# Graph network with two gathered layers and a dense mean: degrees summed by ScalarE and TensorE, weights grown in PSUM, the last two row groups interleaved

### What is the reference?

```python
# relational layers (2): weights of relations from 8 bases
W = einsum('rb,bio->rio', coeff[l], basis[l])
msg = einsum('ni,rio->rno', h, W)[etype, src] * norm
h = segment_sum(msg, dst, 2500) + bias[l]          # relu after the first
...
x = layernorm(x + h)
# mean layers (3): here edge_index = (src, dst) is read as dst = src, src = dst
h = x @ W_in + b_in
deg = maximum(segment_sum(ones, dst, n), 1.0)
for l in range(3):
    agg = segment_sum(h[src], dst, n) / deg
    h = relu(agg @ W_agg[l] + h @ W_self[l] + b_hid[l])
out = layernorm(x + h @ W_out + b_out)
```

### What was edited?

1. The degrees: blocks of 125 rows by 500 columns are loaded five at a time, ScalarE casts each of the 100 blocks from bytes to bf16, and TensorE multiplies it with a matrix of ones, adding 20 blocks of one column range in a PSUM bank. DVE makes the ones once, and takes maximum and reciprocal as before.
2. The relations' weights that DVE sums from eight bases (48 operations for layer 0, 64 for layer 1) have their partial sums in PSUM (banks 1 and 5); the last of eight operations writes to SBUF.
3. The last two groups: the group before the last takes its post steps 11 to 13 between the last group's apply matmuls; the last group's post has a bank of its own, and the half products stand between its steps. The DVE scaling, the ScalarE casts and the conversions are put in another order.

```diff
-            for k in range(10 if l == 0 else 14):
+            for k in range(10 if l == 0 else 14 if g < NW - 2 else 11):
...
+D_LOAD = {418 + 6 * q: q for q in range(JB)}
+D_BLOCK = {}
+for b_ in range(NC * JB):
+    D_BLOCK.setdefault(426 + 6 * b_ // 5, []).append(b_)
+D_SUM = {451 + 24 * c: c for c in range(NC)}
...
+                part = bank[5 if q else 1][:, :].rearrange("p (k o) -> p k o", o=256)
...
                 if b == 0:
-                    e.tensor_scalar(o, bas[l][:, b, :, :], c, None, ALU.mult).then_inc(s_chore, 1)
+                    e.tensor_scalar(part, bas[l][:, b, :, :], c, None, ALU.mult).then_inc(s_chore, 1)
                 else:
-                    e.scalar_tensor_tensor(o, bas[l][:, b, :, :], c, o, ALU.mult, ALU.add).then_inc(s_chore, 1)
+                    e.scalar_tensor_tensor(part if b < 7 else o, bas[l][:, b, :, :], c, part, ALU.mult, ALU.add).then_inc(s_chore, 1)
...
-        def dve_degree(e, j):
-
-            e.wait_ge(s_d8[j % 2], 16 * (j // 2 + 1))
-            if j == 0:
-                e.tensor_copy(rdeg[0:PB, :], D8[0:PB, 0, 0:N]).then_inc(s_dacc, 1)
-            else:
-                e.wait_ge(s_dacc, j)
-                e.tensor_tensor(rdeg[0:PB, :], D8[0:PB, j % 2, 0:N], rdeg[0:PB, :], ALU.add).then_inc(s_dacc, 1)
+        def dve_ones(e):
+
+            e.wait_ge(s_cnt, T)
+            e.memset(Mr[:, 0, :], 1.0).then_inc(s_ones, 1)
...
+                if l == 1 and t == T - 4:
+                    dve_carry1(e, l, NW - 1)
+                if l == 1 and t == T + 1:
+                    for u in range(4):
+                        dve_scale(e, u)
...
+        def act_degree(e, b):
+
+            q = b // 5
+            if b == 0:
+                e.wait_ge(s_cnt, T)
+            if b >= 5:
+                e.wait_ge(s_dpe, b - 4)
+            e.wait_ge(s_d8[q % 2], 16 * (q // 2 + 1))
+            e.copy(Dr[0:PB, b % 5, :], D8[0:PB, q % 2, b % 5 * CH:(b % 5 + 1) * CH]).then_inc(s_dcv, 1)
+
+        def post_bank(g):
+
+            return bank[1 if g < NW - 1 else 0]
...
-        def pe_degree(e, c):
-
-            if c == 0:
-                e.wait_ge(s_dacc, JB)
+        def pe_degree(e, b):
+
+            c, j = divmod(b, JB)
+            if b == 0:
+                e.wait_ge(s_ones, 1)
                 e.wait_ge(s_aw8, NA)
-            if c > 1:
+            if j == 0 and c > 1:
                 e.wait_ge(s_dmax, c - 1)
-            e.matmul(bank[6 + c % 2][:, 0:CH], onef[0:PB, :], rdeg[0:PB, c * CH:(c + 1) * CH], start=True, stop=True).then_inc(s_dsum, 1)
+            e.wait_ge(s_dcv, b + 1)
+            e.matmul(bank[6 + c % 2][:, 0:CH], Mr[0:PB, 0, :], Dr[0:PB, b % 5, :], start=(j == 0), stop=(j == JB - 1)).then_inc(s_dpe, 1)
...
-        def sp_load_degrees(e, j):
-            if j == 0:
+        def sp_load_degrees(e, q):
+
+            c, first = q // 4, q % 4 * 5
+            if q == 0:
                 e.wait_ge(s_ad, 16 * NA)
-            if j > 1:
-                e.wait_ge(s_dacc, j - 1)
-            e.dma_start(D8[0:PB, j % 2, 0:N], Ad[j * PB:(j + 1) * PB, 0:N]).then_inc(s_d8[j % 2], 16)
+            if q > 1:
+                e.wait_ge(s_dcv, 5 * (q - 1))
+            e.dma_start(D8[0:PB, q % 2, 0:N].rearrange("p (j n) -> p j n", n=CH),
+                        Ad[first * PB:(first + 5) * PB, c * CH:(c + 1) * CH].rearrange("(j p) n -> p j n", p=PB)).then_inc(s_d8[q % 2], 16)
...
             for k in range(8):
                 pe_apply(e, 1, last, k)
-            for u in range(HALVES):
-                pe_half(e, u)
+                if k in (1, 4, 7):
+                    pe_post(e, last - 1, (11, 12, 13)[k // 3])
             for k in (11, 12, 13):
                 pe_post(e, last, k)
+                for u in range(2 * (k - 11), 2 * (k - 10)):
+                    pe_half(e, u)
...
+            act_post(e, 1, last - 1, 11)
+            act_post(e, 1, last - 1, 12)
             act_post(e, 1, last, 7)
-            act_block(e, 106)
-            act_block(e, 107)
             act_post(e, 1, last, 9)
-            act_block(e, 108)
-            e.wait_ge(s_sum, 2 * T)
-            e.wait_ge(s_ad, 16 * NA)
-            for n in range(2):
-                convert(e, n, True)
+            act_post(e, 1, last - 1, 13)
             act_post(e, 1, last, 11)
             act_post(e, 1, last, 12)
             act_post(e, 1, last, 13)
-            act_block(e, 109)
-            for n in range(2, NR):
+            for n in range(106, 110):
+                act_block(e, n)
+            e.wait_ge(s_sum, 2 * T)
+            e.wait_ge(s_dpe, NC * JB)
+            for n in range(NR):
                 convert(e, n, True)
...
-            dve_carry1(e, 1, last)
-            for u in range(5):
+            for u in range(4, 8):
                 dve_scale(e, u)
             dve_post(e, 1, last, 9)
-            for u in range(5, 8):
-                dve_scale(e, u)
             dve_post(e, 1, last, 10)
+            dve_post(e, 1, last - 1, 13)
             for u in range(8, 2 * NC):
                 dve_scale(e, u)
```

More of the change, by code:

```diff
@@ L93 @@
 HALVES = 6
-D_LOAD, D_ADD, D_SUM = ({first + by * j: j for j in range(n)} for first, by, n in ((418, 6, JB), (422, 6, JB), (540, 4, NC)))
+D_LOAD = {418 + 6 * q: q for q in range(JB)}
[3 more added lines that the diff above has]
+D_SUM = {451 + 24 * c: c for c in range(NC)}
 A_LOAD = {min(TW * g + 20, T - 1): g for g in range(NW)}
@@ L222, in program @@
         ZA = ZA.rearrange("p s (q c) -> p s q c", c=ZC)
+        Dr = Nr.rearrange("p a b -> p (a b)")[:, 0:5 * CH].rearrange("p (s n) -> p s n", n=CH)
         diag = [v[:, k, h * 128:(h + 1) * 128] for v in (xw, xT) for k in range(2) for h in range(2)]
@@ L263, in program @@
         s_hot, s_cnt, s_aw8, s_ad = (sem("s_" + n) for n in ("hot", "cnt", "aw8", "ad"))
-        s_d8, s_dacc, s_dsum, s_dmax, s_rdeg = ([sem("s_d8_0"), sem("s_d8_1")], sem("s_dacc"), sem("s_dsum"), sem("s_dmax"), sem("s_rdeg"))
+        s_d8 = [sem("s_d8_0"), sem("s_d8_1")]
+        s_ones, s_dcv, s_dpe, s_dmax, s_rdeg = (sem("s_" + n) for n in ("ones", "dcv", "dpe", "dmax", "rdeg"))
         s_a8 = [sem(f"s_a8_{i}") for i in range(NP)]
@@ L417, in dve_weight @@
                 o = W[:, :, r * 256:(r + 1) * 256]
+                part = bank[5 if q else 1][:, :].rearrange("p (k o) -> p k o", o=256)
                 c = cf[:, l * 64 + r * 8 + b:l * 64 + r * 8 + b + 1]
-                if b == 0:
[L420 to L423, removed]
-                    e.tensor_scalar(o, bas[l][:, b, :, :], c, None, ALU.mult).then_inc(s_chore, 1)
-                else:
-                    e.wait_ge(s_chore, i - 1)
-                    e.scalar_tensor_tensor(o, bas[l][:, b, :, :], c, o, ALU.mult, ALU.add).then_inc(s_chore, 1)
+                if i > 1:
+                    e.wait_ge(s_chore, i - 1)
+                if i == 0:
+                    e.wait_ge(s_bas0, 32)
+                if i == 59:
+                    e.wait_ge(s_bas1, 16)
+                if b == 0:
+                    e.tensor_scalar(part, bas[l][:, b, :, :], c, None, ALU.mult).then_inc(s_chore, 1)
+                else:
+                    e.scalar_tensor_tensor(part if b < 7 else o, bas[l][:, b, :, :], c, part, ALU.mult, ALU.add).then_inc(s_chore, 1)
                 return
@@ L457, in dve_counts @@
                 e.tensor_scalar(Nr[:, u % NSL, :], iotN[:, :], bcol[:, u:u + 1], None, ALU.is_equal).then_inc(s_hot, 1)
-        def dve_degree(e, j):
-            e.wait_ge(s_d8[j % 2], 16 * (j // 2 + 1))
-            if j == 0:
-                e.tensor_copy(rdeg[0:PB, :], D8[0:PB, 0, 0:N]).then_inc(s_dacc, 1)
-            else:
-                e.wait_ge(s_dacc, j)
-                e.tensor_tensor(rdeg[0:PB, :], D8[0:PB, j % 2, 0:N], rdeg[0:PB, :], ALU.add).then_inc(s_dacc, 1)
+        def dve_ones(e):
+            e.wait_ge(s_cnt, T)
+            e.memset(Mr[:, 0, :], 1.0).then_inc(s_ones, 1)
         def dve_reciprocal(e, c):
             rc = rdeg[:, c * CH:(c + 1) * CH]
-            e.wait_ge(s_dsum, c + 1)
+            e.wait_ge(s_dpe, JB * (c + 1))
             e.tensor_scalar(rc, bank[6 + c % 2][:, 0:CH], 1.0, None, ALU.max).then_inc(s_dmax, 1)
@@ L479, in dve_low @@
             e.wait_ge(s_put, 2 * g + 2)
-            e.scalar_tensor_tensor(hsP[:, g % NP, 1, :], bank[1][:, 0:256], mask[:, g:g + 1], hsP[:, g % NP, 0, :].bitcast(F32),
+            e.scalar_tensor_tensor(hsP[:, g % NP, 1, :], post_bank(g)[:, 0:256], mask[:, g:g + 1], hsP[:, g % NP, 0, :].bitcast(F32),
                                    ALU.mult, ALU.subtract).then_inc(s_lo0, 1)
@@ L591, in dve_layer @@
                         dve_unit(e, gi, c, mo)
[L592 to L595, removed]
+                    if t == 420:
+                        dve_ones(e)
+                    if t in D_SUM:
+                        dve_reciprocal(e, D_SUM[t])
         def act_diag(e, m_):
@@ L673, in act_post @@
                 e.wait_ge(s_x1t, g + 1)
```

(26 more changed lines are left out.)

### Where does the old version spend its time?

The page is one execution under the profiler, slowest core; times in us unless marked ns, Lnnn a source line. Parts: engine busy times, 40 slices in busy tenths (PEclk is TensorE's granted clock), DMA queues, the critical chain, the costliest instruction groups (busy, mean ns, idle before and its releaser), DMA issues.

```text
span 2042.4 us, 32022 instructions
## 1 busy us (share of the span) xinstructions
PE 1669.1 (82%) x9599; PEld 1396.5 (68%) x9599; DVE 1246.4 (61%) x4064; ACT 426.2 (21%) x941; POOL 1309.6 (64%) x1314
## 2 busy tenths in 40 slices
PE   3687778778778777777898988997777897899997
PEld 2576666667666566566777777776666786677776
DVE  5867765566566555456677677676665865333355
ACT  1101111111111111111322322222111212433332
POOL 5877777777777777477777777777888775300000
PEclk9978999999899999989999999999889999899998
DMA  7333344444444444244444444444444442220011
GB/s 229 89 108 108 111 115 115 119 116 115 118 116 115 118 115 115 80 124 130 129 125 129 130 124 133 127 125 143 128 132 125 122 130 68 65 59 1 5 42 46
DMA packets 134349, 221.63 MB, mean 109 GB/s; under 512 B 66730, under 2 KB 87098, under 8 KB 134174
## 3 DMA queue, kind: packets, MB, share of 16 engines
q0 software_dynamic: 62016, 169.04, 29.5%
q1 hardware_dynamic: 67166, 45.62, 7.8%
q10 hardware_dynamic: 4992, 4.88, 0.8%
HBM read 202.30 MB, written 17.13 MB: 107 GB/s over the span
## 4 chain that ended last, share of the span: by engine, by line
PE 46%; DMA 35%; POOL 9%; issue 6%; DVE 3%; ACT 1%; DVEq 0%; ACTq 0%; SPq 0%; POOLq 0%
DMA RY<-in_x,si 20%; PE bank L858 19%; DMA RY<-H,si 13%; POOL RY L309 9%; PE bank L1042 9%; PE bank L750 7%; PE bank L802 2%; PE bank L1009 2%; PE bank L1056 2%; PE bank L733 1%; DMA RX<-in_basis 1%; PE bank L778 1%; PE bank L781 1%; PE bank L1106 1%; PE bank L717 1%
## 5 line engine op out<-in xcount | busy, mean ns | idle before, releaser
L858 PE MATMUL bank<-RY 128*128 128x128 f32 x5160 | 794.6, 295 | 288.4 <-DMA RY<-in_x,si 163.7
L858 PEld LDWEIGHTS bank<-RY 128*128 128x128 f32 x5160 | 696.8, 201 | 398.3 <-DMA RY<-in_x,si 210.3
L309 POOL DMA_INDIRECT RY<-H,si x645 | 651.4, 1010 | 214.4 <-issue 149.9
L309 POOL DMA_INDIRECT RY<-in_x,si x645 | 631.3, 979 | 212.6 <-issue 137.1
L575 DVE TENSOR_SCALAR RY<-iot,c,wgt 128x128 f32<-128x128 f32 x1290 | 454.6, 358 | 383.1 <-PE bank L858 381.0
L628 ACT CAST RY<-bank 128x320 uint8<-128x320 f32 x215 | 91.4, 425 | 733.9 <-PE bank L733 731.0
L457 DVE TENSOR_SCALAR RY<-iotN,bcol 128x320 bf16<-128x320 f16 x645 | 209.9, 325 | 0.0
L1042 PE MATMUL bank<-Ar,hs 125*128 125x500 f32 x800 | 202.7, 404 | 0.0
L564 DVE TENSOR_TENSOR RY<-RY,bank 128x256 f32 x430 | 179.4, 417 | 23.3 <-issue 12.7
L750 PE MATMUL bank<-RX,RY 128*128 128x256 f32 x704 | 188.0, 396 | 0.7 <-DVE RY L564 0.7
L750 PE MATMUL bank<-RY 128*128 128x256 f32 x704 | 182.1, 385 | 4.5 <-DVE RY L564 4.2
(11 more groups left out here) (130 smaller groups left out, 1288.0 us busy)
## 6 DMA issues: line engine op xcount, KB each, us to landing
RY<-in_x,si POOLq DMA_INDIRECT x645, 2.8
RY<-H,si POOLq DMA_INDIRECT x645, 2.8
Ad<-RY SPq DMA_DIRECT2D x215, 40.0 KB
A<-Ad SPq DMA_DIRECT2D x22, 312.5 KB, 3.3
D<-Ad SPq DMA_DIRECT2D x20, 305.2 KB
RX<-in_basis ACTq DMA_DIRECT2D x2, 2048.0 KB, 30.0
AhG<-Ad SPq DMA_DIRECT2D x6, 610.4 KB
H<-RY SPq DMA_DIRECT2D x22, 128.0 KB
```

Source lines behind the costliest of these rows:

```text
L309: e.indirect_dma_start(G[0:k, n % NG, :], None, table, bass.IndirectOffsetOnAxis(ap=si[0:k, t:t + 1], axis=0)).then_inc(s_land[n % NG], 16)
L858: mm = e.matmul(bank[2 + wg % 3][:, c * 128:(c + 1) * 128], G[0:k, n % NG, c * 128:(c + 1) * 128], S[0:k, n % NSS, :], start=(i == 0), sto ...
```

### How fast was the old version?

| what | value |
|---|---|
| median of three executions | 2042.45 us |
| profiled execution, its span | 2044.95 us, 2042.4 us |
| TensorE matmuls busy | 1669.1 us (82%) |
| DVE busy | 1246.4 us (61%) |
| ScalarE busy | 426.2 us (21%) |
| GpSimd busy | 1309.6 us (64%) |
| mean granted TensorE clock | 0.951 |
| gathers of layer 0 and of layer 1 (line 309) | 645 x 979 ns, 645 x 1010 ns |
| degree additions (line 466) | 19, 2749 to 2771 ns |
| weight operations of DVE in SBUF (line 427) | 98, median 746 and 750 ns |

### What was predicted before the run?

Both graph layers were taken to run at the pace of GpSimd's gathers. From 2042 us, 36 for the degrees and 8 for the tail were subtracted, with zero for the weights, giving 1998 us, range 1984 to 2011.

### What happened to the run time?

New time over old: 0.972, so faster.

The changed kernel takes 1986.28 us (median of four executions, 1984.39 to 1989.04) against 2041.57 us before: ratio 0.972, 95% interval 0.9705 to 0.9736. It is 55 us faster; 44 had been forecast. The profiled execution took 1985.08 us, its span is 1983.3 us.

What follows compares the result with a forecast made beforehand.

Steps and rivals of the forecast that it cites:

- DVE and GpSimd get in each other's way: Degree stretch: a DVE addition over 2500 elements takes 2.76 us, the gather issued beside it 3.36 us; the loss is not made up.
- The degree term: Stretch with degree sums: 119 gathers take 149 us in place of 185 once DVE's additions go; 36 us gained.
- The weights' term: Weights' sums grow in PSUM: gathers may be held less, single DVE operations take longer; zero, give or take 4 us.
- The tail's term: Last gathered sums to final products: 23 us in place of 31 by earlier apply and less queueing; 8 us gained.
- the apply can start about 5 us earlier: Tail: last apply, begun at 1725.3 behind the group before it though sums end at 1719.2, starts about 5 us earlier.
- The other side: Degree stretch: 0.48 us matmuls and some 30 us of waits make TensorE add 34 us; 2068 us; chance of slower 0.03.

### Why was the prediction right, and which term was mis-sized?

**The main cause of the measured outcome.** GpSimd issues the gathers of both layers (indirect DMAs of 128 rows each) back to back, 0.95 us each and 0.30 us between, so it has no slack, and whatever lengthens a gather lengthens the kernel. A DVE operation that reads two tensors from SBUF holds the gather that is issued while it runs: all 19 gathers issued within one of the 2.76 us degree additions were held. Both large parts of the change do away with such operations: with the degree additions alone put back the kernel took 2022.5 us, with the weights alone put back 2000.3 us, against 1986.3 us changed and 2041.6 before. That is 36 and 14 of the 55 us. What the 1290 gathers take beyond 0.95 us each sums to 62 us in the profile of the kernel before and to 11 us in that of the changed one.

**It is the place of the operands, not DVE's time.** The prediction only said that DVE and GpSimd get in each other's way. With the degree additions back on DVE in pieces of 500 elements, the kernel took 1998.6 us when they were summed in SBUF, with gathers up to 1.47 us, and 1989.8 us when they were summed in PSUM, with no gather of that stretch above 1.05 us, though DVE was then busy for 90% of it. Moving the work to ScalarE and TensorE was therefore not needed for most of the gain; taking the running sum out of SBUF was. That run moved an input and the result together. The input alone is enough: in the kernel before, 171 gathers were issued within DVE additions that have one input in PSUM and write to SBUF (line 564), and none was held by them. The Trainium skill, page "SBUF — State Buffer", section "SBUF: two separate sides", states that DVE and GpSimd share a pair of SBUF ports under an exclusive lock, and that a DVE operation with two SBUF inputs excludes a GpSimd operation that reads SBUF. The runs agree for gathers, whose indices lie in SBUF: 1.30 us within an addition from SBUF, 0.95 us within one that has its sum in PSUM.

**The length counts too.** Put back in pieces of 2500 elements the degrees cost 36 us, in pieces of 500 summed in SBUF 12 us, for the same number of elements. A held gather ended 0.81 to 0.83 us after the addition, for all 19 held ones of the kernel before. So a 2.76 us addition, longer than the 1.25 us from one gather to the next, always catches one and holds it for 1.9 us on average (36 us in 19), while of 95 additions of 0.67 us only 35 caught one, for 0.34 us on average (12 us in sum).

**The degree term was right.** The step "119 gathers at 1.25 us in place of 1.55, 36 us gained" was measured as 36 us, by the run with the degree additions put back (2022.5 us) and by the gathers' starts in that stretch (36.4 us less than before).

**The weights' term failed.** The step "zero, give or take 4 us" measured 14 us. The forecast named both sides, gathers that are held less and DVE operations that take longer, and set them against each other without a price. The operations' length hardly changes (746 to 750 ns in SBUF, 749 ns in PSUM; only the first of eight rises, from 480 to 747 ns), and the gathers beside them gained the whole 14 us. In the kernel before 164 gathers began between 32 and 260 us, one in 1.39 us, in the changed kernel 168 between 32 and 250 us, one in 1.30; what they take beyond 0.95 us each sums to 18 us before and 3 us after. Of 55 gathers issued within one of the 98 weight operations with two SBUF inputs, 32 were lengthened, to 2.3 us at most. These operations did to layer 0 what the degrees did to layer 1; the cause that priced one term at 36 us was not applied to the other. The measured time lies in the forecast range all the same, 2 us above its lower end: the range had room for a term that the sum had missed, and that is partly luck.

**The tail's term was near in size, by another way.** 8 us were forecast, all of them between the last gathered sums and the final products (23 us in place of 31). That stretch became only 3.5 us shorter (27.8 in place of 31.3); from the last gather to the end the profiled executions show 6.2 us. No run undid the tail alone, but the 55 us less the 36 and 14 leave 5. The step "the apply can start about 5 us earlier" failed: it began 6.3 us after the last gathered sums, before 6.1, because four scalings stand in front of the last addition of sums on DVE. With them behind it the apply began 2.6 us after the sums, yet the time stayed at 1986.2 us. By the timelines, the gain lies behind the apply's start: the last group's LayerNorm, without scalings in between, is done 2.0 us sooner after it, and the post matmuls from there to the final products take 7.7 us in place of 9.5, though the half products now stand among them. In the kernel before TensorE waited 3.7 us for that LayerNorm, and the 20 post matmuls behind it ran at a granted clock of 0.50, half of full speed, and took 6.1 us; in the changed kernel it waited 1.7 us, the clock was 1.00, and they took 3.2 us. The forecast had no term for this; no run separates it from the new order.

**The other side did not come.** The price of a degree matmul, scaled by length to 0.48 us, was 0.376 us; 100 of them brought TensorE to 91% of the stretch (137 of 150 us), and it waited for ScalarE's casts for 25 us in 24 waits, yet the gathers stayed at 1.24 us. That the ring of 16 buffers between the gathers and TensorE takes up waits of this size is the likely reason; no run changed the ring.

### What carries over to other kernels?

Where GpSimd issues indirect DMAs back to back, look for gathers that are longer than the median, and for the DVE operation that ran when they began; price the disturbed engine, not the disturbing one. An accumulation on DVE with its running sum in PSUM cost DVE the same time here (0.67 us for 500 elements either way) and left the gathers alone; if it must stay in SBUF, short pieces cost less than long ones (12 us against 36). When one such operation explains a loss, search the whole kernel for others of its form before a term is set to zero.

### What did the runs show of the hardware that had not been expected?

A held gather is not slowed in proportion: it ends 0.81 to 0.83 us after the addition's end, for additions of 2.76 us and of 0.67 us, and a gather that began 0.21 us before an addition, or only 0.01 us before one in the run with the long additions put back, was not held at all. Gathers issued in the last 0.08 us of a short addition kept their 0.95 us as well. This looks as if only a gather's first tenth of a microsecond or so needs what the addition occupies; that is an inference from these times.

DVE operations with one input and the result in SBUF held gathers only in part. In the kernel before, 102 of 518 gathers issued within the comparisons of 0.34 us that build the selection matrices (line 575) ended 0.80 to 0.84 us after the comparison, and 35 of 75 within the bf16 comparisons of 0.30 us that serve the edge counts (line 457); these 137 lost 7 us in sum. A copy from bytes to f32 of 1.65 us (line 463) held its gather to 1.79 us, while none of 14 gathers issued within reciprocals of 3.28 us (line 473) was held. So two inputs from SBUF are not the only form that does it; which of the one-input operations do was not tested.

Additions of GpSimd in SBUF stretch those of DVE: with the scalings put behind the last addition of sums, a DVE addition of 128x256 in the LayerNorm took 1.37 us beside GpSimd's, in place of 0.42.
